# Second pass of an attention block: one PE step moved by a place, and loads and stores issued four tiles at a time

## What was changed

In PE's order of a tile, the four turns of attn for tile i+2 now stand ahead of the second half of the channel side of tile i+1, not behind it; ACT's copy of the turned attn moves ahead of its eviction of that half in the same way. DVE's order stays. SP now works in groups of four tiles: it waits for all four to be ready, then issues four stores, four loads of x (tiles g+8 to g+11) and four loads of attn. Attn is loaded for tiles g+10 to g+13, with tiles 8 and 9 ahead of the loop; it still has 8 slots.

```diff
-GROUP = 1
+GROUP = 4
+A2_LEAD = 10
...
+            def load_attn(n):
+                q = n % A2_SLOTS
+                sp.wait_ge(attnT_ready, n - A2_SLOTS + 1)
+                sp.dma_start(attn2[:, q, :], attn_dram[n]).then_inc(attn2_loaded[q], 16)
+
+            for n in range(A2_SLOTS, A2_LEAD):
+                load_attn(n)
             for g in range(0, NS, GROUP):
 
+
+                for h in range(2):
+                    sp.wait_ge(y_ready[h], g + GROUP)
                 for i in range(g, g + GROUP):
                     q = i % X_SLOTS
-                    for h in range(2):
-                        sp.wait_ge(y_ready[h], i + 1)
                     sp.dma_start(y_st[i], ring[:, q, :]).then_inc(y_stored[q], 16)
                 for n in range(g + X2_AHEAD, g + X2_AHEAD + GROUP):
                     if X_SLOTS <= n < NS:
                         q = n % X_SLOTS
                         sp.wait_ge(y_stored[q], 16 * (n // X_SLOTS))
                         sp.dma_start(ring[:, q, :], x_st[n]).then_inc(x2_loaded[q], 16)
-                for n in range(g + A2_SLOTS, g + A2_SLOTS + GROUP):
+                for n in range(g + A2_LEAD, g + A2_LEAD + GROUP):
                     if n < NS:
-                        q = n % A2_SLOTS
-                        sp.wait_ge(attnT_ready, n - A2_SLOTS + 1)
-                        sp.dma_start(attn2[:, q, :], attn_dram[n]).then_inc(attn2_loaded[q], 16)
+                        load_attn(n)
...
                 turn_back(i, 0)
+                if i + 2 < NS:
+                    turn_attn(i + 2)
                 if i + 1 < NS:
                     channel_side(i + 1, 1)
-                if i + 2 < NS:
-                    turn_attn(i + 2)
...
                 leaky(i, 0)
+                if i + 2 < NS:
+                    copy_attnT(i + 2)
                 if i + 1 < NS:
                     evict(i + 1, 1)
-                if i + 2 < NS:
-                    copy_attnT(i + 2)
```

## What the kernel has to compute

```python
# x: (16, 64, 64, 512) float32, 65536 tokens of 512 channels; K = 128
def conv(xn):                       # xn = group norm of x, 32 groups
    q    = einsum('bhwc,dc->bhwd', xn, Wq) + bq
    attn = einsum('bnc,kc->bnk', q.reshape(b, h * w, c), Mk)
    attn = softmax(attn, axis=1)                       # over the tokens
    attn = attn / (1e-9 + attn.sum(axis=2, keepdims=True))
    out  = einsum('bnk,ck->bnc', attn, Mv) + bv
    out  = (out - mean) * rsqrt(var + 1e-5) * gamma + beta   # over all tokens
    out  = out + xn
    return where(out > 0, out, 0.2 * out)
return x + conv(group_norm(x))
```

## Baseline

| what | value |
|---|---|
| median of 3 executions | 1635.76 us |
| the profiled execution's own time | 1635.28 us |
| its span | 1633.4 us |
| PE busy | 1578.5 us, 97% |
| DVE busy | 1227.4 us, 75% |
| ACT busy | 940.3 us, 58% |
| granted PE clock, mean | 0.985 |
| transfers in the second pass, most slices | 390 to 396 GB/s |
| from one store's issue to the next in the second pass | 6.02 us (1202.94 and 1208.96) |

### Its profile

One profiled execution on the slowest core, in us unless ns is written; L12 is line 12 of the kernel. 1 busy time (PEld: TensorE's weight loads), 2 busy tenths in 40 slices (PEclk: granted clock), 3 DMA queues, 4 the chain that ended last, 5 costly groups with the idle time before them and its releaser, 6 DMA issues.

```text
span 1633.4 us, 27913 instructions
## 1 busy us (share of the span) xinstructions
PE 1578.5 (97%) x10008; PEld 1271.5 (78%) x10008; DVE 1227.4 (75%) x2321; ACT 940.3 (58%) x1580; POOL 902.4 (55%) x705
## 2 busy tenths in 40 slices
PE   6999999999999999999879999999999999999997
PEld 6677777777777777776558888888888888888886
DVE  6688888888888888886647767677777667776776
ACT  5666666666666666665425555555555555555554
POOL 0267777777777777778833344334433444344332
PEclk9999999999999999999859999999999999999999
DMA  9656666666665666565626999999999999999995
GB/s 350 208 212 218 224 210 211 224 214 217 215 225 205 218 222 219 208 218 204 228 84 211 391 384 390 392 390 396 391 390 391 390 392 390 395 390 390 391 388 208
DMA packets 94056, 473.42 MB, mean 290 GB/s; under 512 B 10320, under 2 KB 11360, under 8 KB 44768
## 3 DMA queue, kind: packets, MB, share of 16 engines
q1 hardware_dynamic: 93920, 471.65, 77.5%
HBM read 303.83 MB, written 167.77 MB: 289 GB/s over the span
## 4 chain that ended last, share of the span: by engine, by line
PE 93%; issue 2%; DVE 2%; POOL 1%; DMA 1%; ACT 1%; SPq 0%; POOLq 0%; DVEq 0%; ACTq 0%
PE ps L499 20%; PE ps L468 13%; PE ps L632 8%; PE ps L616 7%; PE ps L506 5%; PE ps L604 5%; PE ps L605 4%; PE ps L607 4%; PE ps L606 4%; PE ps L635 4%; PE ps L636 4%; PE ps L637 4%; PE ps L592 3%; PE ps L531 3%; PE ps L524 3%
## 5 line engine op out<-in xcount | busy, mean ns | idle before, releaser
L418 POOL TENSOR_TENSOR stage<-ring,r_bc 128x1024 f32<-128x1024 f32 x128 | 305.3, 2385 | 460.6 <-DVE ps L1035 454.7
L915 DVE BATCH_NORM_STATS2 bnst<-ring 128x6 f32<-128x512 f32 x512 | 316.1, 680 | 56.3 <-ACT ring L698 56.2
L499 PE MATMUL ps<-ring,ATs 128*128 128x512 f32 x768 | 354.0, 597 | 0.6 <-ACT soft L685 0.5
L1035 DVE TENSOR_TENSOR ps<-ps,stage 128x512 f32<-128x512 f32 x256 | 177.8, 694 | 224.9 <-PE ps L607 222.5
L774 ACT ACTIVATE ps<-ps 128x512 f32<-128x512 f32 x256 | 149.0, 582 | 310.3 <-DVE ps L1035 310.3
L1041 DVE TENSOR_TENSOR ring<-ps,ring 128x1024 f32<-128x1024 f32 x256 | 300.4, 1215 | 3.6 <-ACT ps L774 3.6
L698 ACT ACTIVATE ring<-ps 128x1024 f32<-128x1024 f32 x256 | 248.0, 1020 | 54.7 <-PE ps L468 54.4
L468 PE MATMUL ps<-ident,stage 128*128 128x128 f32 x2048 | 246.7, 274 | 10.5 <-DMA stage<-in_x_dram 9.3
L468 PEld LDWEIGHTS ps<-ident,stage 128*128 128x128 f32 x2048 | 228.5, 141 | 12.6 <-issue 5.8
L499 PEld LDWEIGHTS ps<-ring,ATs 128*128 128x128 f32 x768 | 136.0, 190 | 124.0 <-issue 122.4
L768 ACT ACTIVATE stage<-ps,Tcol,rstd 128x512 f32<-128x512 f32 x256 | 199.3, 778 | 47.0 <-PE ps L637 46.6
(11 more groups left out here) (147 smaller groups left out, 2691.4 us busy)
## 6 DMA issues: line engine op xcount, KB each, us to landing
stage<-in_x_dram SPq DMA_DIRECT2D x128, 1024.0 KB, 5.1
ring<-in_x_dram SPq DMA_DIRECT2D x128, 1024.0 KB, 9.9
out_dram<-ring SPq DMA_DIRECT2D x128, 1024.0 KB, 7.4
attn_spill<-attn SPq DMA_DIRECT2D x128, 256.0 KB, 2.2
attn<-attn_spill SPq DMA_DIRECT2D x128, 256.0 KB, 10.0
ring<-in_L_conv_Wq_dram SPq DMA_DIRECT2D x1, 1024.0 KB, 8.4
ring<-in_L_conv_Mk_dram SPq DMA_DIRECT2D x1, 256.0 KB, 5.2
ring<-in_L_conv_Mv_dram SPq DMA_DIRECT2D x1, 256.0 KB, 4.2
```

What stands on the lines that cost most here:

```text
L418: pool.tensor_tensor(xr[:, i % 2, :, :], xt, r_bc[:, b % 2, :].unsqueeze(1).to_broadcast([P, 4, CC]), ALU.mult).then_inc(xr_ready, 1)
L499: pe.matmul(bank, ATs[:, par, c, :], ring[:, n % X_SLOTS, c * ST:(c + 1) * ST], start=(c == 0), stop=False, skip_group_check=True)
L915: ins = dve.bn_stats(bnst[:, s // SB % 2, c, s % SB, :], ring[:, s % X_SLOTS, c * ST:(c + 1) * ST])
```

## Measured

The edit cost 4.9% of the run time.

The changed kernel took 1717.26 us (median of 5 executions, 1710.83 to 1718.15) against 1634.34 us before (5 executions, 1634.03 to 1636.63): 4.89% slower, ratio 1.0489 over all executions, 95% interval 1.0474 to 1.0504. The medians lie 83 us apart, where the prediction had 19, and the time is outside its range. The profiled execution took 1718.15 us, with a span of 1716.4 us.

A forecast was written before the change was run, and what follows sets the result against it. The prediction took a loop between PE and DVE, 6.02 us a tile, as the bound, with the transfers a close second. It summed 1635.8 + 7.4 (end) + 12 (waits for x) = 1655 us, range 1641 to 1682.

The forecast's parts named there:

- The moved turn is worth nothing: In PE's tile order: turning attn earlier gains 0 us, because DVE is still busy when ACT's copy ends.
- The longer end costs 7.4 us: At the kernel's end: four stores go out together once the last tile is ready, adding 7.4 us.
- The first load of x comes too late behind four stores: In each of 29 groups: x lands after 13.6 to 14.8 us, wanted after 13.8; PE waits 12 us altogether.
- Attn about on time, half a microsecond of its lateness hidden: In each group: attn of tile g+10 comes at about 22.4 us or little later, idle PE hiding half a microsecond.
- The way to a faster kernel: In most tiles the split waits for ACT; the earlier turn returns two thirds of 33.7 us: 1621 us, chance 0.07.

## Afterwards

### Why the prediction was right in direction and wrong in size

The main cause of the 83 us: in each group of four tiles the loads of x and attn stood in the queue behind four stores, too late for PE. The first load of x landed 15.0 to 16.5 us after the group's first store was issued (15.8 on average), PE wanted it after 13.8, and so PE stood idle for x once in each of 29 groups, 62.9 us in all (about 0.3 us of each wait it had there before, too). With the same transfers in the same groups but the loads ahead of the stores the kernel took 1642.7 us, not 1717.26, and PE waited for no transfer.

- **The moved turn is worth nothing: right.** The prediction said that DVE's unbroken run of two additions and the split sets the tile, since ACT's copy was already 0.10 us early. With that move alone the kernel took 1634.66 us against 1634.2 before (ratio 0.9997, 0.9987 to 1.0006); the copy was 1.05 us early and PE's wait of 0.34 us stayed.
- **The longer end costs 7.4 us: right.** Four stores at the end instead of one made the stretch from the last addition to the end 12.15 us long, not 4.66: 7.5 us more.
- **The first load of x comes too late behind four stores: the mechanism was right, its size was the step that failed.** The prediction let the load land after 13.6 to 14.8 us, so that PE would wait 0 to 1.0 us in each group, and took 12 us in all. Measured were 15.0 to 16.5 us, all beyond its upper bound, and 1.2 to 2.7 us after PE wanted x, never 0. This has two parts. Where nothing else came between, the landing took 15.0 to 15.25 us, and 14.8 when the five transfers were alone: the upper bound of the prediction was about the true time, its middle too short. In 21 of the 29 groups a 16 KB packet of the queue that the profile calls instruction came in between, and the landing took 15.6 to 16.5 us, as one of the 16 DMA engines (in two groups two) ended up to 1.5 us after the others. Bytes divided by the rate of all engines together do not see that.
- **A term that the sum did not have: PE's clock.** In 11 of 29 groups the idle time for x was followed by a stretch in which PE was granted 1.2 GHz in place of 2.4.
- **Attn about on time, half a microsecond of its lateness hidden: too kind.** In the changed kernel it seemed so, with 8 short waits, but only because the wait for x had already delayed PE. With only x of the group's first tile moved ahead of the stores, the first load of attn in a group landed 24.6 to 26.7 us after the group's first issue, where PE, when not already held up, wanted it after about 22.5, and the kernel still took 1708.39 us.
- **The way to a faster kernel**, that the split waits for ACT in most tiles, did not occur: in the kernel before the waits of the second pass show no wait of the split for ACT at all.

The 75 us of the groups come apart as follows, against 24.20 us for four tiles before. The 8 groups without an instruction packet took 25.45 us on average: 10.0 us in all. The 10 with one and the full clock took 26.33: 21.3 us. The 11 with one and the lower clock took 28.15: 43.5 us. PE's mean wait for x was 1.6, 2.2 and 2.6 us in them, so that of the 1.82 us between the last two about 0.4 go with the longer wait and the rest with the clock. Had all 29 been like the first 8, the groups would have lost 36 us and the kernel would have taken about 1678 us (an estimate from these numbers). No run removed the packets or the clock's fall, so these shares rest on the comparison of groups within one trace.

Sum with measured terms: 1634.3 + 7.5 (the end) + 0 (the turn) + 75 (the groups, with packets and clock) = 1717 us.

### What to carry to other kernels

When transfers that share one queue are grouped, work out for the first load of a group when it is issued, what stands ahead of it, and when it is wanted; a lead of eight tiles becomes one of five with groups of four. Issue what somebody waits for ahead of what nobody waits for: with the loads ahead of the stores the same groups lost nothing in the pass, and groups of two with stores first were short enough (1637.53 us). After a wait is removed, look for the one that it hid, as the two can run side by side. And read a landing time over all groups and not in three or four: here they lay in two clusters, 15.0 to 15.25 and 15.6 to 16.5 us, for a reason that no single group shows.

### What the runs showed of the hardware that was not expected

- A transfer of 1 MB landed more than a microsecond later where one packet of 16 KB of another queue came among it. Four stores and a load, 5.24 MB alone in the queue, landed 14.8 us after the first issue (354 GB/s over all, where the steady mix ran at 393). With one packet of the instruction queue among them the same 5.24 MB landed after 16.35 us: fifteen of the sixteen semaphore steps were there by 14.8 us, and the last was 1.5 us late. No run took the packet away.
- A wait of 2 to 3 us for x cost PE more than itself in 11 of 29 groups: its granted clock stood at 0.50 for 3 to 7 us, and a group took 28.15 us on average where others with an instruction packet took 26.33.
- The same 9.4 MB a group took two different courses: with loads first the DMA engines stayed at a share of 1.00 and 394 GB/s, with stores first they fell to a share of 0.81 to 0.94 and 320 to 372 GB/s, because PE, standing idle, set the next group off late. A DMA share below one here was the effect of the wait and not a sign of spare time.
